# Two chained 3x3 convolutions on one core: row pairs in another order, y stored in 4 KB lines, loads of x issued by ScalarE

## The chip, the cores and the metric

The kernel runs on 1 core of one Trainium2 chip. What counts is the device time of one execution in microseconds. Three runs of the kernel before took 3387.5, 3400.11 and 3404.55 us; their median is 3400.11 us. The engines are named as the profile names them: PE (TensorE, with its weight loads as PEld), DVE (VectorE), ACT (ScalarE), POOL (GpSimd) and SP (SyncE, which issues transfers).

## The reference, cut to what matters

x has the shape 16 x 16 x 512 x 512 (images, channels, rows, columns) in float32. Two layers follow each other. Both normalise over groups of two channels (`_gn`), convolve, and add the result to what came in:

```python
x = x + _L0_conv_ref(_gn(x), L0_conv_w_experts, L0_conv_bias, L0_conv_fc_w, L0_conv_fc_b)
x = x + _L1_conv_ref(_gn(x), L1_conv_weight_int8, L1_conv_scale_weight, L1_conv_bias)
```

In layer 0 each image has its own 3 x 3 kernel: the means of the channels of the normalised image go through a small linear layer and a softmax over three experts, and the three experts' kernels are mixed by that. Its border is a reflection of the image, and its arithmetic is float32:

```python
pooled = x.mean(axis=(2, 3))
routing = jax.nn.softmax(pooled @ fc_w.T + fc_b, axis=1)
kernels = jnp.einsum('bn,noihw->boihw', routing, w_experts)
```

In layer 1 the kernel is fixed and of integers, the input is divided by one scale for the whole tensor (its greatest absolute value over 128), rounded to integers, and the border is zero.

## The kernel before, in words

There are two stages, with a short turn between them. The first takes each image of x through layer 0 and writes the result, y, to a buffer `mid` in device memory. The second reads `mid` chunk by chunk, does layer 1 and writes `out`. The greatest value that the second needs is known only after the whole first stage.

An image is cut into `KC` = 16 chunks of 32 rows. A chunk in SBUF is 128 partitions (two rows x 16 channels, four times) by four row places of 514 columns. Each float32 matmul of the first stage takes 32 or 64 partitions in and writes 32 partitions (two rows of 16 channels) of one PSUM bank of 512 columns. Row pairs that lie within 64 partitions are made in `evens` (line 446), and pairs whose four input rows lie in two other quadrants in `odds` (line 465), which goes over its places twice. One call of `image` on TensorE goes through 16 steps `k`; steps 2d and 2d + 1 make the even and the odd row pairs of chunks 2d and 2d + 1 together, so a pair of steps ends the convolution of two chunks (`conv_done` rises by 24). PSUM holds two such halves, so step `k` waits for ScalarE's copy of step `k` - 2.

What each engine does in the first stage, for image b:

- ScalarE, `evacuate` (lines 376 and 381): copies one half of PSUM into `y[:, k % 2, :]` with a bias, and squares it for the statistics of the second layer. `y` has two places, so a copy waits until the stores of the place's last content have landed (`mid_out`).
- SyncE: `store(b, d, e)` writes a place of `y` to `mid` in eight transfers of 32 rows x 2 x 512 values; `load_x` brings a chunk of the next image into the place that is free. The order is written out in `image` on SyncE: the stores of step 2d, then a wait until the pair of chunks is convolved (line 246), then one load, then the stores of step 2d + 1 (these wait for `y_done`, the copy), and then the second load.
- VectorE, `statistics` (line 602): four instructions on each chunk that has landed, for the next image, four chunks ahead of the convolution's place; between them `greatest` (line 676), a maximum over the squares of a step. After chunk 11, the last to be loaded, `late_means` makes the sums (`spread`, line 625).
- TensorE needs these in step 14: after the first half of its even pairs, `group_means` (line 473) multiplies `spread`. From there a chain over VectorE, GpSimd and ScalarE makes the weights of the next image; step 15 waits for them in `mean_sums` (line 480), and the next image's step 0 uses them. `group_means` also waits for the copy of step 13, and `centres` in step 0 for that of step 15, since they write into these halves of PSUM.

The loops run over two images at a time, since places of x alternate. In the second stage the loads of `mid` and the stores of `out` are issued by SyncE, 256 of 1 MB each. Its convolution is bfloat16: to each chunk twelve matmuls of 128 partitions (line 559) and 24 of 32 x 32 (lines 564 and 574).

## Time and profile before

| | |
|---|---|
| median of three runs | 3400.11 us |
| the profiled execution, its own time | 3411.88 us |
| its span, first to last instruction | 3410.1 us |
| mean granted TensorE clock | 0.966 of full speed |
| busy: PE, DVE, ACT, POOL | 2871.4, 2561.9, 1581.6, 134.0 us |
| DMA queue q1 (all data), share of 16 engines | 89.5% |
| transfers of y to `mid` | 2048 of 128 KB, 4.3 us to landing (median) |
| loads of x | 256 of 1028 KB, 8.1 us to landing (median) |

The first stage ends near 2010 us, and the second takes the rest. Busy shares over the whole span mix these two. What is read below is therefore taken from stretches: the steady first stage from 60 to 1900 us, a stretch of 400 us in the second, and one end of an image (near 397 to 426 us) instruction by instruction. Times of timelines are from the span's start.

### The profile page before, as it was taken

How to read it: one execution, taken by the hardware profiler on the slowest of the kernel's cores; microseconds unless marked ns; L12 is line 12 of the kernel's file. 1: busy time of each engine (PE TensorE's matmuls, PEld its weight loads, DVE VectorE, ACT ScalarE, POOL GpSimd, SP SyncE). 2: the span in 40 equal slices, each digit the busy share in tenths (PEclk: the TensorE clock that was granted, in tenths of full speed). 3: DMA queues.
4: the chain of work that ended last, by engine and by line, in shares of the span. 5: the costliest groups of instructions: out<-in, count | busy, mean ns of one | idle time of the engine just before them, and what ended most of it. 6: DMA issues, size and time to landing. Idle time of an engine off the chain costs nothing.

```text
span 3410.1 us, 112690 instructions
## 1 busy us (share of the span) xinstructions
PE 2871.4 (84%) x46406; PEld 1081.3 (32%) x46406; DVE 2561.9 (75%) x2775; ACT 1581.6 (46%) x1057; POOL 134.0 (4%) x438
## 2 busy tenths in 40 slices
PE   2898898888898888888899968888888888888887
PEld 1333333333333333333333323332222222223222
DVE  7666676666666676676676439999989888988887
ACT  1554555554554554555555544444333333333332
POOL 1000000000000000000000000000000000000000
PEclk9999999999999999999999989999999999999999
DMA  8988898898898898888888767999999999999998
GB/s 306 297 284 263 276 292 266 276 286 260 286 303 272 277 297 262 273 277 288 272 280 297 241 212 300 421 426 406 392 389 391 378 381 381 389 383 382 380 381 325
DMA packets 276853, 1086.81 MB, mean 319 GB/s; under 512 B 45648, under 2 KB 45648, under 8 KB 178128
## 3 DMA queue, kind: packets, MB, share of 16 engines
q1 hardware_dynamic: 276432, 1080.84, 89.5%
q8 instruction: 308, 5.05, 0.6%
q14 instruction: 113, 0.93, 0.1%
HBM read 543.79 MB, written 536.87 MB: 317 GB/s over the span
## 4 chain that ended last, share of the span: by engine, by line
issue 49%; DMA 18%; PE 16%; DVE 9%; POOL 3%; ACT 3%; SPq 1%; DVEq 0%; POOLq 0%; ACTq 0%
DMA xs<-mid 16%; PE acc L559 5%; PE acc L465 5%; DVE xs L799 4%; PE acc L446 4%; DVE y L784 3%; ACT y L412 2%; PE acc L574 1%; PE acc L564 1%; POOL rstd L310 1%; DMA xs<-in_x 1%; POOL diff L305 1%; DVE bn L602 1%; SPq L273 1%; SPq L237 0%
## 5 line engine op out<-in xcount | busy, mean ns | idle before, releaser
L602 DVE BATCH_NORM_STATS2 bn<-xs 128x6 f32<-128x512 f32 x1024 | 631.3, 681 | 522.5 <-DMA xs<-in_x 521.1
L465 PE MATMUL acc<-xs,w 32*32 32x512 f32 x24480 | 925.5, 600 | 94.1 <-PE acc L465 51.4
L412 ACT ACTIVATE y<-xs,q_bias,q_scale 128x2048 f32 x256 | 536.5, 2096 | 837.8 <-DMA xs<-mid 735.5
L559 PE MATMUL acc<-xs,w 128*128 128x512 bf16 x3072 | 741.7, 392 | 168.5 <-DVE xs L799 159.6
L376 ACT ACTIVATE y<-acc,y_bias 128x2048 f32<-128x2048 f32 x256 | 503.6, 1967 | 738.4 <-PE acc L465 395.8
L446 PE MATMUL acc<-xs,w 64*32 64x512 f32 x12192 | 785.5, 624 | 39.8 <-issue 39.4
L799 DVE SCALAR_TENSOR_TENSOR xs<-acc,out_scale,xs 128x1024 f32 (+1 forms) x512 | 641.5, 1279 | 45.3 <-PE acc L574 42.8
L676 DVE TENSOR_REDUCE maxs<-squared 128x2048 f32 (+1 forms) x256 | 581.9, 2273 | 86.2 <-ACT squared L381 76.2
L465 PEld LDWEIGHTS acc<-xs,w 32*32 32x32 f32 x24480 | 396.7, 103 | 607.1 <-issue 537.4
L381 ACT ACTIVATE squared<-y,minus_mean 128x2048 f32<-128x2048 f32 x256 | 513.0, 2004 | 34.1 <-ACT y L376 7.0
L559 PEld LDWEIGHTS acc<-xs,w 128*128 128x128 bf16 x3072 | 285.7, 100 | 622.3 <-issue 308.7
L446 PEld LDWEIGHTS acc<-xs,w 64*32 64x32 f32 x12192 | 244.0, 110 | 500.2 <-issue 497.5
L784 DVE TENSOR_SCALAR y<-y 128x2048 f32<-128x2048 f32 x256 | 313.3, 1224 | 84.5 <-ACT y L412 80.8
L786 DVE TENSOR_SCALAR xs<-y 128x2048 bf16<-128x2048 f32 x256 | 314.9, 1230 | 8.8
L574 PE MATMUL acc<-xs,w 32*32 32x512 bf16 x3024 | 212.5, 376 | 61.8 <-PE acc L564 61.8
L564 PE MATMUL acc<-xs,w 32*32 32x512 bf16 x3024 | 211.9, 378 | 0.0
L574 PEld LDWEIGHTS acc<-xs,w 32*32 32x32 bf16 x3024 | 67.0, 90 | 207.4 <-issue 181.3
L305 POOL TENSOR_TENSOR diff<-xs 128x8 f32<-128x8 f32 x256 | 52.0, 203 | 1695.2 <-DVE bn L602 1690.3
L473 PE MATMUL acc<-spread,cst 128*128 128x48 f32 x32 | 9.1, 377 | 113.7 <-DVE spread L625 113.7
L564 PEld LDWEIGHTS acc<-xs,w 32*32 32x32 bf16 x3024 | 55.8, 90 | 129.4 <-issue 102.2
L386 ACT ACTIVATE expo<-logit 128x3 f32<-128x3 f32 x16 | 3.3, 205 | 196.2 <-DVE logit L647 196.2
L446 PE MATMUL acc<-ends_x,w 64*32 64x512 f32 x96 | 54.4, 709 | 27.1 <-issue 26.0
(91 smaller groups left out, 435.7 us busy)
## 6 DMA issues: line engine op xcount, KB each, us to landing
xs<-in_x SPq DMA_DIRECT2D x256, 1028.0 KB, 8.1
mid<-y SPq DMA_DIRECT2D x2048, 128.0 KB, 4.3
xs<-mid SPq DMA_DIRECT2D x256, 1024.0 KB, 14.3
out<-xs SPq DMA_DIRECT2D x256, 1024.0 KB, 12.4
ends_x<-in_ends SPq DMA_DIRECT2D x16, 257.0 KB, 8.3
squared<-in_w_int SPq DMA_DIRECT2D x1, 864.0 KB, 4.8
cst<-in_consts SPq DMA_DIRECT2D x1, 440.0 KB, 4.7
we<-in_w_experts SPq DMA_DIRECT2D x1, 288.0 KB, 12.0
```

The source lines that it names most:

```text
L376: nc.scalar.activation(y[:, k % 2, :], acc[:, k % 2 * CW:(k % 2 + 1) * CW], ACT.Identity, bias=y_bias[:, odd:odd + 1]).then_inc(y_done, 1)
L381: nc.scalar.activation(squared[:, k % 2, :], y[:, k % 2, :], ACT.Square, bias=minus_mean[:, bass.ds(b, 1)], accum_out=squares[:, bass.ds(n ...
L412: nc.scalar.activation(y[:, u % 2, :], xs[:, j * RING + u, 0:CW], ACT.Identity, scale=q_scale[:, bass.ds(b, 1)], bias=q_bias[:, bass.ds(b, ...
L446: made = nc.tensor.matmul(acc[quadrant((2 * i + q) % G), at:at + W], w32[half, odd, dx * T:(dx + 1) * T], rows[:, dx:dx + W], start=(dx == ...
L465: made = nc.tensor.matmul(acc[quadrant((2 * i + 1 + q) % G), at:at + W], w32[quadrant(r), odd, (3 + dx) * T:(4 + dx) * T], rows[:, dx:dx + W],
L559: nc.tensor.matmul(acc[:, at(a)], w8[:, (3 * a + dx) * P:(3 * a + dx + 1) * P], far(a)[:, dx:dx + W], start=(dx == 0), stop=(dx == 2))
L574: made = nc.tensor.matmul(acc[to, at(a)], w8[r, EDGE + (3 + dx) * T:EDGE + (4 + dx) * T], far(a + 1)[r, dx:dx + W], start=False, stop=(dx ...
L602: last = nc.vector.bn_stats(bn[:, odd, i * G + a, :], rows[:, a, 1:W + 1])
L676: nc.vector.tensor_reduce(out=maxs[:, bass.ds(n, 1)], in_=squared[:, k % 2, :], axis=AX, op=ALU.max).then_inc(range_done, 1)
L784: nc.vector.tensor_scalar(y[:, u % 2, :], y[:, u % 2, :], QMAX, ROUND, ALU.min, ALU.add).then_inc(clipped_done, 1)
L786: nc.vector.tensor_scalar(q16[:, u * G:(u + 1) * G, 1:W + 1], y[:, u % 2, :].rearrange("p (b w) -> p b w", b=G), ROUND - QMAX, ROUND, ALU. ...
L799: nc.vector.scalar_tensor_tensor(out=kept, in0=made, scalar=out_scale[:], in1=kept, op0=ALU.mult, op1=ALU.add).then_inc(out_done, 1)
```

## The change

Three things are changed. First, the row pairs of two chunks lie in another order: in the layout of x that the host makes, in the quadrants and banks that the matmuls write (`evens`, `odds`, `_quadrant`), in the taps and edges of the second convolution, and in the order in which the result is put together. The number of matmuls and their shapes stay. Second, with this order a partition of `y` holds lines of 1024 values that go to `mid` as they are: step 2d is stored by two transfers of 64 rows, and step 2d + 1 by six (two of 32 rows with both lines, four of 32 rows with one), 8 in place of 16 for two chunks. Third, the loads of x of all but the first 20 chunks, and those of `ends_x` after the first two, move from SyncE to ScalarE: there `loads` stands ahead of the copy of step 2d + 1 and issues both loads as soon as the two chunks are convolved.

```diff
-SENT = 8 * 16
+SENT = (2 * 16, 6 * 16)
...
                 def store(b, d, e):

                     sp.wait_ge(y_done, b * KC + (2 * d + e + 1 + AHEAD))
-                    for i in range(2):
-                        for to in range(G):
-                            a = (to - 2 * i - e) % G
-                            rows = slice(to * T, (to + 1) * T)
...
+                    to = mid_pairs[b * (KC // 2) + d]
+                    if e == 0:
+                        for a in range(2):
+                            rows = slice(2 * a * T, 2 * (a + 1) * T)
+                            sp.dma_start(to[:, rows, a * HALF:(a + 1) * HALF].rearrange("h r w -> r h w"),
+                                         y[rows, 0, :].rearrange("r (h w) -> r h w", h=2)).then_inc(mid_out[0], 16)
+                    else:
+                        for q in range(G):
...
                 def image(b, odd, left):
                     for d in range(KC // 2):
                         store(b, d, 0)
-
-                        for c in (2 * d, 2 * d + 1):
-                            if c % 2 == 0:
-                                sp.wait_ge(conv_done, 12 * KC * b + 24 * (d + 1))
...
+                        store(b, d, 1)
...
             def _(act):
+                def load_x(b, i, odd):
+                    act.wait_ge(x_in[i % RING], 16 * (b * (KC // RING) + (i // RING + 1)))
+                    act.sem_inc(load_turn, 1)
+                    c = chunk_of(i)
+                    act.dma_start(xs[:, slot_of(c, odd), :], x[b, c]).then_inc(x_in[i % RING], 16)
+
+                def loads(b, d, odd, left):
+
+                    act.wait_ge(conv_done, 12 * KC * b + 24 * (d + 1))
+                    for c in (2 * d, 2 * d + 1):
+                        if c < KC - LEAD:
+                            load_x(b + 1, c + LEAD, 1 - odd)
+                        elif left > 1:
+                            load_x(b + 2, c - (KC - LEAD), odd)
+                            if c == KC - 1:
+                                act.dma_start(ends_x[:, odd, :, :], ends[b + 2]).then_inc(ends_in[odd], 16)
...
+                        if k % 2 and left > 0:
+                            loads(b, k // 2, odd, left)
                         evacuate(b, k, odd)
...
-                                at = (2 * i + h) * W
-                                made = nc.tensor.matmul(acc[quadrant((2 * i + q) % G), at:at + W], w32[half, odd, dx * T:(dx + 1) * T],
+                                at = (2 * h + i) * W
+                                made = nc.tensor.matmul(acc[quadrant(q), at:at + W], w32[half, odd, dx * T:(dx + 1) * T],
...
+                            for t in range(G):
+                                h, lower = q % 2, t % 2 ^ second
...
+                                at = (G + 2 * (t % 2) + t // 2) * W
+                                made = nc.tensor.matmul(acc[quadrant(2 - 2 * (q // 2) + (h ^ t % 2)), at:at + W],
```

SyncE, kernel before, first pair of chunks in the loop, from the end of the stores of step 2d (line 237) to the second load; the six rows of further stores between the two loads repeat and are left out.

```order
L237 DMA mid<-y 32x2x512
L246 ISA
L210 ISA [waits conv_done]
L213 ISA [waits x_in0]
L213 DMA xs<-in_x 128x2056
L232 REGISTER_ALU
L237 ISA [waits y_done]
L237 DMA mid<-y 32x2x512
...
L213 ISA [waits x_in1]
L213 DMA xs<-in_x 128x2056
```

The second load stands behind eight stores, which wait for a copy by ScalarE.

SyncE, changed kernel, the same pair of chunks: the stores of step 2d are line 238, and those of step 2d + 1 lines 245 and 249.

```order
L238 ISA [waits y_done]
L238 DMA mid<-y 64x2x1024
L238 ISA
L238 DMA mid<-y 64x2x1024
L233 REGISTER_ALU
L245 ISA [waits y_done]
L245 DMA mid<-y 32x2x1024
L249 ISA
L249 DMA mid<-y 32x1024
```

No load is left in this queue, and no wait for `conv_done`.

ScalarE, changed kernel, between the squares of step 2d (line 401) and the copy of step 2d + 1 (line 396); before, the wait for `mid_out1` followed the squares at once.

```order
L401 ACTIVATE squared,squares<-y,minus_mean 128x2048
L383 ISA
L376 ISA [waits conv_done]
L379 ISA [waits x_in0]
L379 DMA xs<-in_x 128x2056
L379 ISA [waits x_in1]
L379 DMA xs<-in_x 128x2056
L394 REGISTER_ALU
L395 ISA [waits mid_out1]
L396 ACTIVATE y<-acc,y_bias 128x2048 [waits conv_done]
```

Both loads now stand next to each other, and the copy of step 2d + 1 behind them.

## Rows read from the trace of the kernel before

**Rows 1.** Busy time by stretch: first stage, an image's end, second stage; columns first
```profile
core 0: us, PE busy (x) PEld busy (x) DVE busy (x) ACT busy (x) POOL busy (x), PEclk, DMA share, GB/s
300.00:420.00 120.00, 101.55 (x2104) 37.76 (x2112) 75.19 (x92) 60.87 (x45) 4.76 (x17) 0.95 0.85 269
...
415.70:422.50 6.80, 6.77 (x77) 2.55 (x85) 4.38 (x12) 0.00 (x0) 3.94 (x7) 0.54 0.94 336
...
2300.00:2700.00 400.00, 328.56 (x2694) 117.45 (x2692) 362.36 (x299) 155.76 (x75) 0.00 (x0) 0.99 1.00 392
```

**Rows 2.** Groups of instructions from 60 to 1900 us; columns in the first line
```profile
line engine op names shapes xcount | busy us, mean ns | idle before us <-releasers
L465 PE MATMUL acc<-xs,w 32*32 32x512 f32 x22950 | 867.3, 601 | 86.5 <-PE acc L465 47.6 <-issue 34.1 <-DVEq L671 2.6
L446 PE MATMUL acc<-xs,w 64*32 64x512 f32 x11465 | 741.9, 626 | 38.7 <-issue 38.3 <-ACT y L376 0.3
L602 DVE BATCH_NORM_STATS2 bn<-xs 128x6 f32<-128x512 f32 x960 | 591.8, 681 | 520.9 <-DMA xs<-in_x 519.6 <-DVE y_bias L670 0.2
...
L446 PE MATMUL acc<-ends_x,w 64*32 64x512 f32 x95 | 53.9, 710 | 27.1 <-issue 26.0 <-DVE base_mean L664 1.1
...
L473 PE MATMUL acc<-spread,cst 128*128 128x48 f32 x30 | 8.5, 374 | 60.7 <-DVE spread L625 60.7
```

**Rows 3.** Timeline of PE at an image's end; columns in the first line
```profile
start us, us, engine line op out<-in xcount [idle before <-releaser]
395.95 1.07 PE L465 MATMUL acc<-xs,w 32*32 32x512 f32 x10 [1.68 <-issue]
396.95 5.38 PE L446 MATMUL acc<-xs,w 64*32 64x512 f32 x96
...
406.15 3.40 PE L465 MATMUL acc<-xs,w 32*32 32x512 f32 x96 [0.45 <-PE acc L465]
409.48 2.82 PE L446 MATMUL acc<-xs,w 64*32 64x512 f32 x48
415.73 0.66 PE L473 MATMUL acc<-spread,cst 128*128 128x48 f32 x2 [3.43 <-DVE spread L625]
...
416.68 5.36 PE L446 MATMUL acc<-xs,w 64*32 64x512 f32 x48
...
425.35 0.54 PE L480 MATMUL acc<-sums_of_x,w 128*32 128x3 f32 x12
```

**Rows 4.** Timeline of SP's issues in the same stretch
```profile
397.41 0.38 SPq L213 DMA_DIRECT2D xs<-in_x  x1
399.33 5.49 SPq L237 DMA_DIRECT2D mid<-y  x8
405.07 0.38 SPq L213 DMA_DIRECT2D xs<-in_x  x1
```

**Rows 5.** Timeline of DVE in the same stretch
```profile
403.12 2.47 DVE L602 BATCH_NORM_STATS2 bn<-xs 128x6 f32<-128x512 f32 x4 [4.12 <-DMA xs<-in_x]
405.50 2.27 DVE L676 TENSOR_REDUCE maxs<-squared 128x2048 f32 x1
...
409.17 0.22 DVE L613 SCALAR_TENSOR_TENSOR st_early<-st_early 128x1 f32<-128x1 f32 x1
411.60 2.47 DVE L602 BATCH_NORM_STATS2 bn<-xs 128x6 f32<-128x512 f32 x4 [2.21 <-DMA xs<-in_x]
```

**Rows 6.** Timeline of ACT in the same stretch
```profile
409.90 1.97 ACT L376 ACTIVATE y<-acc,y_bias 128x2048 f32<-128x2048 f32 x1 [3.10 <-PE acc L465]
```

**Rows 7.** Issues on SP by line: duration in ns min/median/max, first and last start; landing
```profile
L213 SPq DMA_DIRECT2D xs<-in_x x256: 340/384/2604, 3.6 to 1871.9; - x128
...
DMA to landing us min/median/max: 4.8/8.1/15.0
...
L216 SPq DMA_DIRECT2D ends_x<-in_ends x16: 531/554/1979, 38.2 to 1785.5; - x16
```

**Rows 8.** Waits of the whole span: who waited for whom, us, times, longest
```profile
PE acc L465 <- ACT y L376: 1.2, 1, 1.2
```

More of the change, by code:

```diff
@@ L455, in odds @@
                         for q in range(G):
-                            for i in range(2):
-                                for lower in range(2):
-                                    h = lower ^ second
-                                    r = (2 * i + 1 + lower) % G
-                                    c, place = 2 * d + h, q
-                                    if r == 0:
-                                        c, place = (c, q + 1) if q < G - 1 else (c + 1, 0)
-                                    rows = rows_of(c, odd)[quadrant(r), place, :] if c < KC else ends_x[quadrant(0), odd, 1, :]
-                                    at = (G + 2 * i + h) * W
-                                    made = nc.tensor.matmul(acc[quadrant((2 * i + 1 + q) % G), at:at + W],
-                                                            w32[quadrant(r), odd, (3 + dx) * T:(4 + dx) * T], rows[:, dx:dx + W],
-                                                            start=(second == 0 and dx == 0), stop=(second == 1 and dx == 2))
-                                    if dx == 2:
-                                        made.then_inc(conv_done if second else firsts_done, 1)
+                            for t in range(G):
+                                h, lower = q % 2, t % 2 ^ second
+                                pair = q // 2 * G + t + lower
+                                c = 2 * d + h + pair // (2 * G)
+                                r = 2 * (pair // 2 % 2) + 1 - lower
+                                place = pair % (2 * G) // G * 2 + pair % 2
+                                rows = rows_of(c, odd)[quadrant(r), place, :] if c < KC else ends_x[quadrant(0), odd, 1, :]
+                                at = (G + 2 * (t % 2) + t // 2) * W
+                                made = nc.tensor.matmul(acc[quadrant(2 - 2 * (q // 2) + (h ^ t % 2)), at:at + W],
+                                                        w32[quadrant(r), odd, (3 + dx) * T:(4 + dx) * T], rows[:, dx:dx + W],
+                                                        start=(second == 0 and dx == 0), stop=(second == 1 and dx == 2))
+                                if dx == 2:
+                                    made.then_inc(conv_done if second else firsts_done, 1)
                 def group_means(b):
@@ L562, in conv1 @@
                         for a in range(G):
-                            r, to = quadrant((a + 2) % G), quadrant(a)
+                            r, to = quadrant(_quadrant(h if a else 1 - h, (a - 1) % G, 3)), quadrant(_quadrant(h, a, 0))
                             made = nc.tensor.matmul(acc[to, at(a)], w8[r, EDGE + dx * T:EDGE + (dx + 1) * T], far(a - 1)[r, dx:dx + W],
@@ L843, in _second_conv @@
     weights = np.zeros((G, T, TAPS1), kernels.dtype)
-    for a in range(G):
-        for dx in range(3):
-            for into in range(G):
-                for step, tile in ((0, own), (-1, above), (1, below)):
-                    if 0 <= into + step < G:
-                        first = (3 * a + dx) * P + (into + a) % G * T
-                        weights[(into + step + a) % G, :, first:first + T] = tile[:, dx * T:(dx + 1) * T]
+    for h in range(2):
+        for a in range(0, G, 2):
+            for dx in range(3):
+                for into in range(G):
+                    for step, tile in ((0, own), (-1, above), (1, below)):
+                        if 0 <= into + step < G:
+                            first = (3 * (2 * h + a // 2) + dx) * P + _quadrant(h, a, into) * T
+                            weights[_quadrant(h, a, into + step), :, first:first + T] = tile[:, dx * T:(dx + 1) * T]
     weights[:, :, EDGE:EDGE + 3 * T] = above
@@ L875, in _image @@
     import numpy as np
-    a = a.reshape(B, KC, G, 2, C, G, W)
-    pairs = [a[:, :, (j + i) % G, :, :, i, :] for i in range(G) for j in range(G)]
+    a = a.reshape(B, KC // 2, 2, G, 2, C, G, W)
+    pairs = [a[:, :, h, _quadrant(h, i, j), :, :, i, :] for h in range(2) for i in range(G) for j in range(G)]
     return np.ascontiguousarray(np.stack(pairs, axis=2).transpose(0, 4, 1, 2, 3, 5)).reshape(B, C, H, W)
```

47 lines of the change are left out of this document (25 added, 22 removed).

## The prediction, made blind

> **What bounds the kernel now.** I read the busy times by stretch first. In the first stage TensorE is busy for 101.55 of 120 us, VectorE for 75, ScalarE for 61, and the DMA engines for 0.85 of it at 269 GB/s; in the second the DMA share is 1.00 at 392 GB/s and VectorE is busy for 362 of 400 us [rows 1]. The change does nothing to the loads, stores and VectorE work of the second stage, so its time stands. In the first stage TensorE is the bound, and the question is what it waits for. The groups of instructions from 60 to 1900 us tell: the matmuls of the odd pairs have 86.5 us of idle time before them, those of the even pairs 38.7 and 27.1, and `group_means` (line 473) has 60.7 us, all of it until VectorE's `spread` [rows 2]. That stretch has 15 ends of an image (30 records, two to each), so TensorE waits there for 60.7 / 15 = 4.05 us on the mean. The rest is mostly "issue", TensorE's own supply of instructions, and the turn between the two passes of an odd step; the change touches neither.
>
> Then I followed one end of an image. The convolution of chunks 10 and 11 ends at 395.95 + 1.07 = 397.02 us [rows 3]. SyncE issues the first load (call it A) at 397.41, then eight stores that take 5.49 us, and the last load of the next image (B) at 405.07, 7.66 us after A [rows 4]. VectorE sits idle for 4.12 us until A is there and starts its statistics at 403.12, 5.7 us after the issue; it then has the maximum and the early means until 409.17 + 0.22 = 409.39, and is idle for 2.21 us more until B is there, at 411.60 [rows 5]. TensorE is ready for `group_means` at 409.48 + 2.82 = 412.30 and starts it at 415.73, 4.13 us after the last statistics began [rows 3]. So the chain that ends last is: end of the pair, load, statistics, `spread`, TensorE. VectorE waits for loads for 520.9 us in this stretch altogether [rows 2], but only at these 15 places does TensorE wait for VectorE's statistics.
>
> **The change part by part.** *The loads on ScalarE.* Both are issued when the pair is convolved. One issue took 384 ns on SyncE (median), so B goes out about 0.4 us after A, and no longer 7.66 us. If A lands as in the end that I followed, its statistics start at 403.1 as now. B's can start when VectorE is through with the early means, at 409.4, unless B takes over 11 us, against a median of 8.1 and a greatest of 15.0 [rows 7]. `group_means` then starts at 409.4 + 4.13 = 413.5 in place of 415.73, and TensorE waits 1.2 us in place of 3.43. The mean end waits 4.05 us now, longer than this one, in which A was there 5.7 us after its issue, against 8.1 for the median load. In the kernel before a load can stand behind eight stores in its queue; in the change it stands behind none, and the two transfers of the even step are issued long before it. So I let every end become like the one followed, an estimate: 15 x (4.05 - 1.2) = 43 us gained. The bounds are nothing (A lands as late as the median, see the rivals) and 60.7 us (no wait left).
>
> *What follows the wait.* After its idle 3.43 us TensorE runs the next 48 even matmuls in 5.36 us, while the 48 before took 2.82 [rows 3]: the granted clock is 0.54 on the mean there [rows 1], so mostly the lower of its two levels, 1.2 in place of 2.4 GHz. A shorter wait may keep the clock. I count nothing for it, as the next thing that TensorE needs, the mixed weights in `mean_sums`, comes 425.35 - 415.73 = 9.6 us after `group_means` began, and at full clock TensorE fills only about 0.95 + 2.82 + 3.40 = 7.2 us of that: the chain over the other engines is then the later one, and moves as a whole with `spread`. If it is not, up to 15 x (5.36 - 2.82) = 38 us more come back.
>
> *What the issues cost ScalarE.* Its copy of an odd step now stands behind two issues, 0.77 us. A copy takes 1.97 us and began 0.35 us after the pass before it ended, at 406.15 + 3.40 = 409.55 [rows 3, 6], so it now ends 3.1 us after. The next odd step needs it 5.38 us later, the length of an even step [rows 3]: covered with 2.3 us to spare, and until now TensorE has waited for a copy once, for 1.2 us [rows 8]. Two places are tighter. `group_means` needs the copy of step 13, which would end at 409.55 + 3.1 = 412.6, before `spread` at 413.5: covered. `centres`, after the first half of an image's step 0, needs the copy of step 15, ahead of which there is also the load of `ends_x` (554 ns) [rows 7]: it ends 0.35 + 0.77 + 0.55 + 1.97 = 3.6 us after the image, and TensorE gets there after 2.75. That is 0.9 us at each end of an image. About 7 of the 15 are the loop's way back, where TensorE has an idle 26.0 us in sum for "issue" [rows 2], 3.7 us each, which covers it. The other 8 cost 7 us. ScalarE has the time: 61 of 120 us busy.
>
> *The stores.* 8 issues in place of 16 relieve SyncE, on which nothing but the loads waited. Lines of 4 KB in place of 2 KB can bring the DMA engines nearer to the second stage's 392 GB/s; half of the bytes are stores, so the share would fall from 0.85 to about 0.77 at best. No TensorE row waits for a store, so I count nothing either way; it is part of why A should not be late. *The order of row pairs.* Count and shapes of the matmuls stay. In an even step two neighbours now write the same quadrant of 32 partitions in two banks. In an odd step of the kernel before, two neighbours already do, and 96 records take 3.40 us there, less for each than in an even step (5.38 us for 96). I take nothing. As bounds, from the mean times of the two forms, 626 and 601 ns: 4% of 742 us, 30 us either way [rows 2].
>
> The sum: -43 + 7 = -36 us. Against the profiled execution's own 3411.88 us that is 3376; its span is 3410.1, and it is 12 us above the median of the runs shown. What is compared is the median, so 3400.11 - 36 = **3364 us**. A measurement of this kernel can tell about 0.5%, 17 us, from no change.
>
> **The rivals.** *The loads are no sooner there.* A, B and the store of the odd step share the same 16 engines, now from two queues. If A lands after the median 8.1 us, its statistics start near 397.4 + 8.1 + 0.3 = 405.8, those of B 6.3 us later, at 412.1, and `group_means` at 416.2: a wait of 3.9 us, as good as the mean of 4.05. Then 15 x 0.15 = 2 us are gained and 7 lost: 3405. For it speaks that A's median is 8.1; against it, that A took 5.7 us in the end followed, where the odd step's stores were only issued from 399.33 on, and that in the change they come no earlier. The Trainium skill, in "DMA: Bandwidth & Descriptors", section "Issuing engines are not separate DMA queues", says that transfers started by different engines run on the same 16 engines and interleave, and that spreading them saves only the sequencer's time, usually small. By that rule this rival is what happens. The trace speaks half against it: the sequencer's time is 5.49 us for eight stores [rows 4], which is not small beside a load.
>
> *ScalarE's issues are slow.* SyncE's issue of a load took up to 2604 ns [rows 7]. On ScalarE the wait is paid by the copy behind it. With the two issues at 4 us in sum, `group_means` waits for the copy of step 13, until 3.6 us after it is ready (gain 7 us), `centres` waits 4.1 us at 8 ends (33 us), and each of the other odd steps, about 105 in these images, begins 0.94 us late (99 us): 3400 + 125 = 3525. It decides from about 2.9 us for the two on, against 0.77 by the median.
>
> *The order costs TensorE*, by the bound above: 3364 + 30 = 3394. *More comes back*: all of the 60.7 us, and some of the clock: 3400 - 61 - 25 + 7 = 3321. That the change does not do what it says can be ruled out from the order of instructions: both loads stand side by side on ScalarE, and their wait for the load four earlier is for one issued two pairs before.
>
> **How the numbers follow.** The forecast has 0.55, more coming back 0.13, no sooner loads 0.16, the order of row pairs 0.07 (either sign, so half of it faster), slow issues 0.09. Faster by over 0.5% (below 3383) takes the first two and a part of the fourth: 0.71; within 0.5% is the third and the rest of the fourth: 0.19; slower: 0.10. The range reaches from 3315, with the bounds of the wait and part of the clock, to 3406, past the rival in which the loads are no sooner there.
>
> **What would show it.** In the profile after: the idle time before `group_means` falls from 60.7 to about 20 us in the same stretch; VectorE's idle time before its last statistics of an image goes; both loads start within 1 us of each other; two issues on ScalarE take about 0.8 us; the idle time before `centres` rises by about 7 us; 96 even matmuls still take 5.4 us; the second stage is as long as before. The prediction is wrong if a load takes over 8 us from ScalarE's queue, if ScalarE's issues block, if TensorE's idle time moves to "issue", or if the second stage changes.

## The result, and the profile after

The changed kernel takes 3385.59 us (median of 20 runs, 3371.63 to 3408.3) against 3399.28 us for the kernel before beside it: a ratio of 0.996, with a 95% interval from 0.9941 to 0.998. It is 14 us faster, where 36 were forecast; a gain of 0.4% is the outcome "within 0.5%", to which the prediction gave 0.19.

| | before | after |
|---|---|---|
| profiled execution: span | 3410.1 us | 3382.4 us |
| first output step of the second stage (VectorE) begins at | 2041.85 us | 2011.11 us |
| last one begins at | 3403.17 us | 3375.51 us |
| queue share: stores of y and the rest / loads of x (60 to 1900 us) | 85.3% together | 45.1% / 40.3% |

So the whole gain lies in the first stage (with the turn behind it): 30.7 us there, and 3.1 us lost in the second (1361.3 against 1364.4 us). The profile before was taken in an execution 12 us above its median and that after in one at its median, so some of the 30.7 us are the execution's. This one pair of profiles therefore can't show where the other 22 of the 36 us went; the experiments below have to.

Groups of instructions of the changed kernel from 60 to 1900 us, the answer to [rows 2] (odd pairs, even pairs, `mean_sums`, `centres`, `group_means`, statistics on VectorE):

```profile
L486 PE MATMUL acc<-xs,w 32*32 32x512 f32 x23334 | 905.8, 604 | 85.7 <-PE acc L486 47.1 <-issue 37.3
L468 PE MATMUL acc<-xs,w 64*32 64x512 f32 x11678 | 736.8, 610 | 33.7 <-issue 33.0
...
L501 PE MATMUL acc<-sums_of_x,w 128*32 128x3 f32 x192 | 8.5, 173 | 20.9 <-DVEq L681 20.9
L506 PE MATMUL acc<-base_mean,cst 32*128 32x1 f32 x32 | 6.4, 268 | 8.6 <-ACT y L396 8.6
L494 PE MATMUL acc<-spread,cst 128*128 128x48 f32 x30 | 6.3, 291 | 16.0 <-ACT y L396 12.0 <-DVE spread L648 3.8
...
L625 DVE BATCH_NORM_STATS2 bn<-xs 128x6 f32<-128x512 f32 x960 | 591.1, 680 | 484.2 <-DMA xs<-in_x 482.2 <-DVE y_bias L693 0.2
```

The wait of `group_means` falls from 60.7 to 16.0 us (about 20 were forecast), but three quarters of what is left is for ScalarE's copy, no longer for `spread`. What does not move is "issue" before the two passes: 37.3 + 33.0 = 70.3 us, against 34.1 + 38.3 = 72.4 before [rows 2]. "Issue" is idle time for which the profile shows no wait on another engine or a transfer. The prediction reads it as TensorE's own supply of instructions, and the text below calls it the supply waits; that is a reading, as no row ties such a wait to the loading of instructions.

The timeline of one end of an image, the answer to [rows 3 to 6]:

```profile
392.76 1.07 PE L486 MATMUL acc<-xs,w 32*32 32x512 f32 x10 [1.92 <-issue]
...
393.76 7.08 PE L468 MATMUL acc<-xs,w 64*32 64x512 f32 x96
394.23 1.56 ACTq L379 DMA_DIRECT2D xs<-in_x  x2
...
399.84 2.48 DVE L625 BATCH_NORM_STATS2 bn<-xs 128x6 f32<-128x512 f32 x4 [8.35 <-DMA xs<-in_x]
...
406.15 2.48 DVE L625 BATCH_NORM_STATS2 bn<-xs 128x6 f32<-128x512 f32 x4
...
408.11 2.81 PE L468 MATMUL acc<-xs,w 64*32 64x512 f32 x48
...
409.96 1.97 ACT L396 ACTIVATE y<-acc,y_bias 128x2048 f32<-128x2048 f32 x1 [4.65 <-issue]
410.01 0.23 DVE L648 TENSOR_SCALAR spread<-cst,st 128x16 f32<-128x16 f32 x1
...
412.06 0.42 PE L494 MATMUL acc<-spread,cst 128*128 128x48 f32 x2 [1.15 <-ACT y L396]
...
412.59 2.81 PE L468 MATMUL acc<-xs,w 64*32 64x512 f32 x48
...
419.83 0.51 PE L501 MATMUL acc<-sums_of_x,w 128*32 128x3 f32 x12 [1.06 <-DVEq L681]
```

Load A is there 5.6 us after its issue (399.84 - 394.23; forecast 5.7), VectorE has no idle time before the last statistics, and these begin 11.9 us after the issue (forecast 409.4 - 397.4 = 12.0). But the even pass of the step before takes 7.08 us in place of 5.38 (the granted clock is 0.76 over it, against 1.00), behind an idle 1.92 us for "issue" (1.68 before). The 48 even matmuls behind `group_means` take 2.81 us, where they took 5.36 at half the clock.

### The profile page after: what moved, and what is told of

Its sections match the earlier page's. It is cut to its first block, busy times and chain, and to the rows that moved or that the text cites. A ratio compares the mean times of both kernels' runs of the same rounds, so it can differ in the third digit from the quotient of the medians.

```text
span 3382.4 us, 109952 instructions
## 1 busy us (share of the span) xinstructions
PE 2899.7 (86%) x46406; PEld 1082.2 (32%) x46406; DVE 2553.1 (75%) x2775; ACT 1573.5 (47%) x1057; POOL 133.5 (4%) x438
## 4 chain that ended last, share of the span: by engine, by line
issue 52%; DMA 17%; PE 14%; DVE 9%; POOL 3%; ACT 3%; SPq 1%; DVEq 0%; POOLq 0%; ACTq 0%
DMA xs<-mid 16%; PE acc L582 5%; DVE xs L822 4%; PE acc L486 4%; DVE y L807 3%; PE acc L468 3%; ACT y L434 2%; POOL rstd L313 1%; PE acc L597 1%; PE acc L587 1%; POOL diff L308 1%; DMA xs<-in_x 1%; DVE bn L625 1%; SPq L276 1%; DVE xs L809 0%
## 5 line engine op out<-in xcount | busy, mean ns | idle before, releaser
L486 PE MATMUL acc<-xs,w 32*32 32x512 f32 x24480 | 950.5, 603 | 90.9 <-PE acc L486 50.2
L582 PE MATMUL acc<-xs,w 128*128 128x512 bf16 x3072 | 767.1, 402 | 146.9 <-DVE xs L822 138.1
L468 PE MATMUL acc<-xs,w 64*32 64x512 f32 x12192 | 766.1, 609 | 34.5 <-issue 33.8
```

The costliest lines, as they stand in the source:

```text
L468: made = nc.tensor.matmul(acc[quadrant(q), at:at + W], w32[half, odd, dx * T:(dx + 1) * T], rows[:, dx:dx + W], start=(dx == 0), stop=(dx ...
L486: made = nc.tensor.matmul(acc[quadrant(2 - 2 * (q // 2) + (h ^ t % 2)), at:at + W], w32[quadrant(r), odd, (3 + dx) * T:(4 + dx) * T], rows ...
L582: nc.tensor.matmul(acc[:, at(a)], w8[:, tap:tap + P], far(a)[:, dx:dx + W], start=(dx == 0), stop=(dx == 2))
```

## The experiments

Each kernel was timed beside the kernel before. Not all ran on one chip, so the ratios are what compares best (0.001 is 3.4 us). "Apart" is the old place of the two loads, "paired" is side by side when the two chunks are convolved, on the engine named. In 5 to 7, 9 to 11 and 13 to 18 one part is changed without those that fit it, so values of `out` lie in other rows or are other values; in 15 most of x is not loaded.

| | loads | stores | rest | median us | ratio, 95% interval |
|---|---|---|---|---|---|
| change | paired, ScalarE, ahead of copy | new | new | 3385.59 | 0.996, 0.9941 to 0.998 |
| 1 | apart, SyncE | new | new | 3389.04 | 0.9965, 0.9936 to 0.9994 |
| 2 | paired, ScalarE, ahead of copy | old | old | 3356.96 | 0.986, 0.9829 to 0.9892 |
| 3 | paired, SyncE | new | new | 3358.49 | 0.9862, 0.9823 to 0.99 |
| 4 | paired, ScalarE, behind copy | new | new | 3377.13 | 0.9929, 0.9898 to 0.996 |
| 5 | as the change | new | second convolution's edges old | 3365.99 | 0.9908, 0.9877 to 0.994 |
| 6 | as the change | new | first convolution's places old | 3383.43 | 0.9938, 0.9914 to 0.9961 |
| 7 | as the change | old | new | 3371.47 | 0.9901, 0.9868 to 0.9934 |
| 8 | paired, SyncE | old | old | 3306.7 | 0.9735, 0.9699 to 0.977 |
| 9 | as 8 | old | second convolution's edges new | 3320.55 | 0.9745, 0.9726 to 0.9764 |
| 10 | as 8 | old | first convolution's places new | 3303.37 | 0.9696, 0.9676 to 0.9717 |
| 11 | as 8 | new | old | 3346.75 | 0.9824, 0.9804 to 0.9843 |
| 12 | paired, ScalarE, behind copy | old | old | 3291.94 | 0.9672, 0.9649 to 0.9694 |
| 13 | as 8 | 4 KB lines, 16 transfers | old | 3422.17 | 1.005, 1.0022 to 1.0078 |
| 14 | as 8 | 2 KB lines, 8 transfers | old | 3373.61 | 0.9901, 0.9864 to 0.9938 |
| 15 | as 8, 64 of 2056 columns | new | old | 3201.71 | 0.9387, 0.9347 to 0.9427 |
| 16 | as 12 | new | old | 3363.29 | 0.9872, 0.9833 to 0.9912 |
| 17 | as 8 | old | 9, edges in another sequence | 3319.26 | 0.9733, 0.9704 to 0.9762 |
| 18 | as 8 | old | 9, blocks of weights by the old index | 3314.03 | 0.9728, 0.97 to 0.9756 |

**1 and 2: the two halves of the change alone.** Number 1 leaves the loads on SyncE:

```diff
             def _(act):
-                def load_x(b, i, odd):
...
-                        if k % 2 and left > 0:
-                            loads(b, k // 2, odd, left)
```

> The order of row pairs and the stores in lines of 4 KB as in the change, the loads of x on SyncE at their old places. Theory 1 (the change gains by the wait at group_means and gives part of it back to ScalarE's copies, which now stand behind the loads): B still stands behind six transfers, so only a part of the wait goes; idle before group_means 40 to 50 us, 5 to 8 us faster than before. Theory 2 (two queues of data slow TensorE's supply of instructions): the same time as here under theory 1, since there is one queue. Theory 3 (the order of row pairs or the long lines cost TensorE something): slower than before by 10 us or more.

Number 2 is the kernel before with nothing but the loads moved:

```diff
             def _(act):
+                def load_x(b, i, odd):
...
+                        if k % 2 and left > 0:
+                            loads(b, k // 2, odd, left)
```

> The kernel before with the loads of x moved to ScalarE alone: old order of row pairs, sixteen transfers of 2 KB lines. Theory 1 and theory 2: like the change, 10 to 15 us faster than before, with about 8 us of idle time before centres and 12 before group_means, ended by ScalarE's copy. Theory 3: 10 us or more faster than the change, so 24 us faster than before.

The stores and the order alone gain 12 us, the loads alone (1 - 0.986) x 3400 = 48. Both together gain 14: the halves do not add up. Something in the new stores or the new order takes back about 34 us (0.996 - 0.986) once the loads stand side by side. Of the theories, 3 comes nearest for number 2, with half of the gain, but it had number 1 slower than before.

**3 and 4: the place on ScalarE.** Number 3 keeps the change but issues both loads on SyncE, ahead of the stores of the odd step; number 4 puts ScalarE's loads behind its copy:

```diff
                 def evacuate(b, k, odd, left):
...
                                          bias=y_bias[:, odd:odd + 1]).then_inc(y_done, 1)
+                    if k % 2 and left > 0:
+                        loads(b, k // 2, odd, left)
```

> The changed kernel with both loads side by side on SyncE, issued when the pair is convolved, ahead of the stores of the odd step; nothing on ScalarE. Theory 1: B is as early as in the change and the copies are not late: idle before centres near 0, before group_means 5 us or less; 10 to 15 us faster than the change, 25 to 30 faster than before. Theory 2: the same, and besides it the idle time of TensorE put down to issue falls by 20 us or more against the change.

> The changed kernel with ScalarE's two loads behind the copy of the odd step and ahead of its squares. Theory 1: the copies are not late, the loads 2 us later: idle before centres near 0; 10 us faster than the change. Theory 2: two queues remain, so the same time as the change.

On SyncE the change is 33 us better (0.9862 against 0.996), and behind the copy some 11 us (0.9929; the intervals overlap). Theory 1 has the waits right: `centres` waits for no copy in either, and `group_means` waits 2.4 and 0.7 us. Theory 2's fall of 20 us in the supply waits is 14 in number 3 (56.2 us). So with the new stores ScalarE's queue costs the change some tens of us. How much of that is the copy behind two issues is not shown, as the intervals of 3 and 4 overlap too.

**5 to 7: what takes it back.** Each undoes one part of the change. In 5 the second convolution takes its edges from the old quadrants (and the blocks of weights of its full matmuls by the old index), in 6 the first convolution writes the old ones, in 7 `store` is the old one:

```diff
-                            r, to = quadrant(_quadrant(h if a else 1 - h, (a - 1) % G, 3)), quadrant(_quadrant(h, a, 0))
+                            r, to = quadrant((a + 2) % G), quadrant(a)
```

```diff
-                                at = (2 * h + i) * W
-                                made = nc.tensor.matmul(acc[quadrant(q), at:at + W], w32[half, odd, dx * T:(dx + 1) * T],
+                                at = (2 * i + h) * W
+                                made = nc.tensor.matmul(acc[quadrant((2 * i + q) % G), at:at + W], w32[half, odd, dx * T:(dx + 1) * T],
```

```diff
-SENT = (2 * 16, 6 * 16)
+SENT = (8 * 16, 8 * 16)
```

> The changed kernel with the second convolution's taps and edge quadrants as they stood before, so that its small matmuls read and write the quadrants of the old order (its layout of y is still the new one, so the values of out are those of other rows). Theory 4, the new order of row pairs costs time in the second stage, where the granted clock of the changed kernel is lower: the second stage falls from 1365 to about 1351 us, its granted clock comes back to about 0.98, and the time to about 3372. Rival, the second stage's length has nothing to do with the edges: second stage 1365, time 3385 as the changed kernel. Neither expects anything of the first stage.

> The changed kernel with the quadrants, banks and order of the first convolution's matmuls as they stood before (layout of x, stores and loads are the new ones, so values of y lie in other rows). Theory 3, the new places of the matmuls cost TensorE in the first stage: the first stage is 10 to 25 us shorter, 3360 to 3375. Rival, Theory 5, the 4 KB stores beside loads from ScalarE's queue cost it: no change, 3385. For both the second stage stays at about 1365 us.

> The changed kernel with the 16 transfers of y in lines of 2 KB of the kernel before (they go to the places of the old order, so rows of mid are exchanged). Theory 5, the 8 transfers in lines of 4 KB, beside loads from ScalarE's queue, hold up the loads or TensorE's supply of instructions: first stage at least 10 us shorter, 3375 or less; then the idle time before the matmuls of both passes falls. Theory 3, the places of the matmuls cost it: no change, 3385, or some us more as SyncE issues twice as many stores. For both the second stage stays at about 1365 us.

The second convolution's part is worth 18 us (0.9908 against 0.996), the stores 20 (0.9901), and the places of the first convolution are not told from nothing (0.9938, the intervals overlap). 18 + 20 = 38 closes the gap of 34. Theory 4 holds (the second stage of number 5 has a granted clock of 0.99, that of the change 0.95), and theory 3 falls. Theory 5 was right on the time and in part on the place: with the old stores the supply waits before the two passes fall to 14.2 us, but TensorE waits 38.7 + 42.5 + 17.7 + 17.0 = 116 us for ScalarE's copies, 95 more than in the change. The first stage of that profile is 10 us shorter, in an execution 6 us above its median. So the rows of waits do not add up to the 20 us; the even passes also run faster there (706.4 us busy for 11712 matmuls, against 736.8 for 11678).

**8: both loads side by side on SyncE, nothing else changed.**

```diff
-                            if c % 2 == 0:
+                            if c % 2 == 1:
                                 store(b, d, 1)
```

> The kernel before with one edit: both loads of a pair of chunks are issued side by side by SyncE when the pair is convolved, ahead of the stores of the odd step, and nothing on ScalarE. The loads' place alone is what counts (my prediction's step): about 43 us gained at the wait of group_means and none lost at centres, 3350 to 3360; and 3335 to 3345 if the stores' queue does not slow the second load. If ScalarE's queue was what helped in the run with the loads alone: 3390 to 3400.

It takes 3306.7 us, 90 us less than before (0.9735) and better than any theory said. More than the wait of `group_means` has gone:

```profile
L465 PE MATMUL acc<-xs,w 32*32 32x512 f32 x24294 | 935.7, 608 | 77.1 <-PE acc L465 51.9 <-issue 22.7 <-DVEq L671 2.1
L446 PE MATMUL acc<-xs,w 64*32 64x512 f32 x12120 | 736.9, 606 | 6.5 <-issue 6.2
...
L473 PE MATMUL acc<-spread,cst 128*128 128x48 f32 x30 | 7.0, 320 | 24.1 <-DVE spread L625 24.1
```

"Issue" before the passes is 22.7 + 6.2 = 28.9 us, against 72.4 before and 70.3 in the change. That is a part of TensorE's idle time that my prediction set aside.

**9 to 12: one part at a time on that base.** Number 9 has the new edges and the new weights of the second convolution, 10 the new places of the first, 11 the stores of the change; 12 is number 2 with the loads behind the copy, by the diff of number 4.

> The kernel before with both loads side by side on SyncE (3306.7 us in the run before, second stage 1353 us), and of the change only the new order in the second convolution: its taps and the quadrants of its edge matmuls (the layout of y is the old one, so values of out are those of other rows). Theory 4, the new edge quadrants cost time in the second stage: second stage about 1365, time 3319 to 3326. Rival, only the first stage makes the change's loss and the difference of the second stages was chance: 3307.

> The kernel before with both loads side by side on SyncE, and of the change only the quadrants, banks and order of the first convolution's matmuls (layout of x and stores are the old ones, so values of y lie in other rows). Theory 3, the new places cost TensorE: 15 to 35 us more than 3307, in the first stage. Rival, they cost nothing (the prediction): 3307.

> The kernel before with both loads side by side on SyncE, and of the change only the stores: eight transfers in lines of 4 KB (with the old places of the matmuls, so rows of mid are exchanged). Theory 5, the longer lines hold up something of the first stage: 20 to 35 us more than 3307, in the first stage, with more idle time before the matmuls of the passes. Rival, the stores are free (the prediction): 3307, or less as SyncE issues half as many.

> The kernel before with the loads issued by ScalarE, now behind the copy of step 2d + 1 and ahead of the squares. With the loads ahead of the copy it took 3357, 50 us more than with both loads on SyncE, and TensorE waited for ScalarE's copies for 123 us in the stretch 60 to 1900 us. Theory A, those copies wait because two issues and their waits stand ahead of them: 3310 to 3330. Theory B, they wait because the stores of y come late (SyncE issues them almost without a gap while the loads run from another queue): 3350 to 3360.

9, 10 and 11 ran on one chip. The places cost nothing (3303.37, and 3306.7 without them on another chip), so number 10 serves as the base there: the edges cost 3320.55 - 3303.37 = 17 us, the stores 43. Against number 8 itself the ratios give 3 us for the edges, with intervals that overlap, and 30 for the stores, clear of them. So the size of the edges' cost leans on number 10, on number 5 (18 us) and on the second stage, where their share lies. Number 10 and number 9 from 2200 to 3200 us, by stretch (the granted clock is the third number from the end):

```profile
2200.00:3200.00 1000.00, 795.21 (x6568) 291.94 (x6660) 898.40 (x741) 387.45 (x185) 0.00 (x0) 0.99 1.00 389
```

```profile
2200.00:3200.00 1000.00, 815.06 (x6489) 295.95 (x6579) 885.11 (x731) 383.22 (x183) 0.00 (x0) 0.95 0.99 384
```

and by groups, the full matmuls and VectorE's output step, number 10 and number 9:

```profile
L558 PE MATMUL acc<-xs,w 128*128 128x512 bf16 x2128 | 502.0, 385 | 160.1 <-DVE xs L798 159.2 <-issue 0.6
...
L798 DVE SCALAR_TENSOR_TENSOR xs<-acc,out_scale,xs 128x1024 f32 x370 | 461.6, 1278 | 11.6 <-PE acc L573 10.1
```

```profile
L561 PE MATMUL acc<-xs,w 128*128 128x512 bf16 x2097 | 525.8, 402 | 140.4 <-DVE xs L801 138.5 <-issue 1.8
...
L801 DVE SCALAR_TENSOR_TENSOR xs<-acc,out_scale,xs 128x1024 f32 x365 | 456.7, 1278 | 42.0 <-PE acc L576 41.4
```

With the new edges the granted clock is 0.95 on the mean in place of 0.99 (more of the time at 1.2 and less at 2.4 GHz), a full matmul takes 402 in place of 385 ns, VectorE waits 41.4 in place of 10.1 us for it, and the transfers run at 384 in place of 389 GB/s: 1.3% of some 1350 us, 17 us. By the output steps' rows of the timelines, the stage is 1343 to 1357 us long in the ten experiments with old edges and 1359 to 1367 in the nine kernels with new ones, 12 us more on the mean; the granted clock from 2200 to 3200 us is 0.97 to 0.99 in the ten and 0.95 or 0.96 in the nine. The kernel before itself is an exception in its one profile: 1361 us at 0.98. So against that profile the change loses only 3 us in the second stage, and the cost of the edges is shown between the experiments.

The stores' share lies in the first stage. Number 11:

```profile
L476 PE MATMUL acc<-xs,w 32*32 32x512 f32 x23895 | 937.9, 608 | 78.8 <-PE acc L476 47.3 <-issue 30.7
L457 PE MATMUL acc<-xs,w 64*32 64x512 f32 x11904 | 734.6, 603 | 22.7 <-issue 21.9
...
L484 PE MATMUL acc<-spread,cst 128*128 128x48 f32 x30 | 6.3, 292 | 2.5 <-DVE spread L636 2.5
```

Here `group_means` hardly waits any more (2.5 us against 24.1 in number 8), and yet the kernel is slower. The supply waits are 52.6 us in place of 28.9. That is about half of what the two passes lose: busy and idle time together are 42.5 ns a matmul in place of 41.7 in the odd pairs and 63.6 in place of 61.3 in the even ones, 48 us over the stretch. The other half lies inside the passes, where no row names a wait.

Number 12, which leaves nothing of the computation out, is the fastest of these: 3291.94 us, 0.9672 of the kernel before. Theory A was right, and the gain is larger than it said. Number 2 and number 12, even pairs, `mean_sums`, `centres` or `group_means`, and ScalarE's copy:

```profile
L456 PE MATMUL acc<-xs,w 64*32 64x512 f32 x11752 | 708.7, 609 | 40.4 <-ACT y L384 39.8 <-issue 0.3
...
L490 PE MATMUL acc<-sums_of_x,w 128*32 128x3 f32 x192 | 9.7, 179 | 53.2 <-ACT y L384 44.9 <-DVEq L668 8.3
L495 PE MATMUL acc<-base_mean,cst 32*128 32x1 f32 x32 | 6.3, 265 | 20.5 <-ACT y L384 20.5
...
L483 PE MATMUL acc<-spread,cst 128*128 128x48 f32 x30 | 6.3, 290 | 17.7 <-ACT y L384 17.7
...
L384 ACT ACTIVATE y<-acc,y_bias 128x2048 f32<-128x2048 f32 x246 | 482.7, 1962 | 762.6 <-DMA mid<-y 364.4 <-issue 255.1 <-PE acc L456 72.0
```

```profile
L475 PE MATMUL acc<-xs,w 32*32 32x512 f32 x24480 | 954.6, 608 | 73.1 <-PE acc L475 49.7 <-issue 20.1 <-DVEq L681 2.2
L456 PE MATMUL acc<-xs,w 64*32 64x512 f32 x12192 | 725.4, 600 | 7.7 <-issue 4.1 <-ACT y L384 3.4
...
L490 PE MATMUL acc<-sums_of_x,w 128*32 128x3 f32 x192 | 9.2, 176 | 33.9 <-DVEq L668 28.8 <-ACT y L384 5.0
L483 PE MATMUL acc<-spread,cst 128*128 128x48 f32 x30 | 6.4, 296 | 11.4 <-DVE spread L635 10.2 <-ACT y L384 1.2
...
L384 ACT ACTIVATE y<-acc,y_bias 128x2048 f32<-128x2048 f32 x256 | 503.5, 1967 | 672.0 <-PE acc L475 395.1 <-PE acc L456 160.8 <-DMA mid<-y 114.1
```

With the loads ahead of the copy TensorE waits 39.8 + 44.9 + 20.5 + 17.7 = 122.9 us for copies, and the copies 364.4 us for stores; behind it 3.4 + 5.0 + 1.2 us and 3.3 more before an image's first matmuls, and 114.1. A late copy makes its stores late, and late stores the copy that needs their place of `y`: that fits these rows, but the chain was not followed store by store.

**13 to 16: what it is in the stores.** On the base of 11, number 13 cuts the transfers into 16 of 128 KB, of 16 or 32 partitions each, and keeps lines of 4 KB, 14 keeps 8 transfers and breaks the lines to 2 KB, 15 takes nearly all bytes of the loads away; 16 is number 12 with the new stores.

```diff
-                            rows = slice(2 * a * T, 2 * (a + 1) * T)
+                            for p in range(4):
+                                rows = slice((4 * a + p) * T // 2, (4 * a + p + 1) * T // 2)
```

```diff
+                    to = mid_pairs[b * (KC // 2) + d, e].rearrange("(r s) c -> r (s c)", s=2).rearrange("r (g a w) -> r g a w", g=4, a=2)
+                    lines = y[:, e, :].rearrange("r (g w) -> r g w", g=4)
...
+                            sp.dma_start(to[:, :, a, :], lines[2 * a * T:2 * (a + 1) * T]).then_inc(mid_out[0], 16)
```

```diff
-                    sp.dma_start(xs[:, slot_of(c, odd), :], x[b, c]).then_inc(x_in[i % RING], 16)
+                    sp.dma_start(xs[:, slot_of(c, odd), 0:n], x[b, c, :, 0:n]).then_inc(x_in[i % RING], 16)
```

> The kernel with side by side loads on SyncE and the change's stores (3347 us), with its 8 stores cut into 16: the lines stay 4 KB, most transfers have half the partitions (rows of mid are exchanged, as in that run). Theory L, the 4 KB lines cost: about 3347. Theory N, few transfers, issued in one go, cost: about 3307.

> The same kernel with 8 stores of the same partitions and bytes, but to places of mid where each line of 2 KB stands alone, so that no line of 4 KB can form (values of mid lie in other places). Theory L: about 3307, and 16 us or more less idle time before the matmuls of the even pairs. Theory N: about 3347.

> The kernel with side by side loads on SyncE and the change's stores (3347 us), where each load in the loops brings 64 columns of a chunk in place of 2056 (the rest of the chunk keeps values of an earlier one, so later images are computed from these). Theory 5, transfers of data hold up TensorE's supply of instructions: the idle time for issue before the matmuls of both passes (22 and 31 us in 60 to 1900 us) falls to a third or less, and the first stage is 60 us or more shorter, of which about 30 are waits for loads at the ends of images. Rival, the supply has nothing to do with the transfers: these idle times stay, and only the waits for loads go, 30 us at most.

> The kernel before with the loads issued by ScalarE behind its copy (3291.94 us), and of the change only the stores in lines of 4 KB (with the old places of the matmuls, so rows of mid are exchanged). If the stores cost what they cost with the loads on SyncE, 40 us: about 3332. If they cost more here, as the change with its loads behind the copy suggests (3377, of which 14 for the edges): 3350 to 3363. If they are free: 3292.

Theories L and N both fall: neither shorter lines (3373.61) nor more transfers (3422.17) bring the 43 us back; both make it worse. "Issue" before the two passes is 40.0 + 22.9 = 62.9 us in 14 and 32.3 + 15.2 = 47.5 in 13, where besides the copies wait 457.4 us for stores. Number 15 settles the other question:

```profile
L476 PE MATMUL acc<-xs,w 32*32 32x512 f32 x24480 | 875.0, 598 | 62.0 <-PE acc L476 53.4 <-issue 4.4 <-DVEq L682 4.3
L457 PE MATMUL acc<-xs,w 64*32 64x512 f32 x12192 | 741.1, 601 | 7.6 <-issue 6.8
```

With nearly all of the loads' bytes gone the supply waits are 4.4 + 6.8 = 11.2 us in place of 52.6, and the odd passes themselves run faster: 875.0 us busy for 24480 matmuls against 937.9 for 23895. So transfers of data hold up TensorE, between the passes and inside them. By which path is not shown. Number 16 is the arrangement nearest to the change, and the stores cost most in it, 0.9872 - 0.9672 = 68 us:

```profile
L486 PE MATMUL acc<-xs,w 32*32 32x512 f32 x23367 | 926.8, 605 | 95.7 <-issue 48.3 <-PE acc L486 46.0
L467 PE MATMUL acc<-xs,w 64*32 64x512 f32 x11712 | 729.5, 603 | 27.1 <-issue 26.6
```

The supply waits are 74.9 us, against 24.2 in number 12. What it is in the new stores that does this stays open.

**17 and 18: what it is in the edges.** On the base of 9, number 17 goes over the same edge matmuls in another sequence, and 18 lets each row pair's full matmuls take a block of weights of their own, by the old index, from the weights packed in the new order:

```diff
-                        for a in range(G):
+                        for a in (0, 2, 1, 3):
```

```diff
-                            tap = (3 * (2 * h + a // 2) + dx) * P
+                            nc.tensor.matmul(acc[:, at(a)], w8[:, (3 * a + dx) * P:(3 * a + dx + 1) * P], far(a)[:, dx:dx + W],
```

> The kernel with the new edges alone (3320.55 us, granted clock 0.95 in the second stage), with the same edge matmuls gone over in the order 0, 2, 1, 3 of the row pairs in place of 0, 1, 2, 3, so that two neighbours never write the same quadrant of 32 partitions (values of out are those of other rows, as in that run). Theory Q, neighbours that write one quadrant are what lowers the clock: clock back to 0.98 or more in the second stage, 3305 to 3310. Rival, the quadrants that are read or the sum of the work matter, not neighbours: clock 0.95, 3320.

> The same kernel with the weights of the full matmuls taken as before, a block for each row pair in place of one for two neighbours, and the new edges (values of out do not fit). Theory D, full matmuls that follow each other with the same weights are what lowers the clock: back to 0.98 or more, 3307. Rival, the edges do it: 0.95, 3320.

Both rivals hold, theories Q and D fall: the granted clock stays at 0.96 and 0.95, and the stage at 1364 us. Number 5 and number 18 have the same packed weights and the same index, and in the second convolution only the quadrants of the edges differ. From 2200 to 3200 us, number 5 and number 18:

```profile
2200.00:3200.00 1000.00, 801.17 (x6606) 293.74 (x6697) 903.37 (x745) 389.54 (x186) 0.00 (x0) 0.99 1.00 391
```

```profile
2200.00:3200.00 1000.00, 820.48 (x6499) 297.51 (x6588) 885.98 (x732) 382.66 (x183) 0.00 (x0) 0.95 0.99 384
```

So it is the quadrants that the edge matmuls read and write, whatever their sequence; which of these, and why the clock falls, stays open.

## Why the prediction was wrong in its size

- *The loads side by side gain 43 us at `group_means`.* Right: 60.7 - 16.0 = 44.7 us, and the chain followed came within 0.1 us (A in 5.6, last statistics 11.9 us after the issue).
- *What follows the wait, "I count nothing for it".* The reasoning held in the main. The clock comes back (the 48 matmuls behind `group_means` take 3.3 us on the mean of the 15 ends, 4.8 before), and the chain to the mixed weights is then the later one: `mean_sums` waits for them at all 15 ends, 20.9 us in place of 12.7 at 9. But the chain does not move quite as a whole: from `group_means` to `mean_sums` it is 8.5 us on the mean in place of 9.3, so some 13 us come back that the sum left out.
- *The two issues and `centres`.* Two issues took 1.0 to 1.6 us in the timeline in place of 0.77, and `centres` waits 8.6 us (forecast 7). *"The copy of step 13 ... covered"* failed by a little: in the timeline the copy ended 411.93 - 408.19 = 3.7 us after its pass, not 3.1, and that pass ended 14.4 us after the pair of chunks, not 12.5, behind the slow pass of 7.08 us. `spread` came as forecast, so `group_means` waits 12.0 us for copies. Behind the copy the change gains some 11 us (the intervals overlap). That the other copies are *"covered with 2.3 us to spare"* held in the change, but not with the old stores, where standing behind the issues costs 64 us (number 2 against 12). Largest there is a place that the prediction left out: `mean_sums` waits 44.9 us for copies. The reading *"once, for 1.2 us"* went by the matmuls; in the kernel before, the weight loads of `mean_sums` already waited for a copy at all 15 ends, 18.6 us in sum, hidden behind the matmuls.
- *"Lines of 4 KB ... No TensorE row waits for a store, so I count nothing either way."* **This step failed.** In the change the stores cost 20 us (number 7), on the other bases 43 and 68. No matmul waits for a store by the rows; what moves are the supply waits, which I had set aside with *"the change touches neither"*. In the change they do stay (70.3 against 72.4), but not because nothing touches them: they fall from 72.4 to between 24 and 32 us where the loads are paired, the stores are the old ones and no copy is late, and stay between 53 and 75 with the new ones. That they depend on the loads' bytes is shown by number 15. These waits are only a part of what the stores cost (about half of what the passes lose in number 11); the rest lies inside the passes, and what it is in the stores stays open.
- *"The order of row pairs ... I take nothing"*, and *"the change does nothing to the loads, stores and VectorE work of the second stage, so its time stands."* **This failed too.** For the first convolution nothing is right (number 10). In the second stage the new edges cost 17 to 18 us (numbers 5 and 9, the latter against 10), though only 3 us against the one profile of the kernel before. That size was inside my bound of 30 us, but I had drawn the bound on the first stage. The stage is at 0.99 or more of its transfers, and I took it that TensorE could not matter there.
- *The sum.* -48 for the loads alone (forecast -36), +20 for the stores, +18 for the edges: -10, against -14 measured. That the loads alone come near to the forecast is luck: in number 2 the supply waits fall by 61 us, which I had at nothing, and TensorE waits 122.9 us for copies, where I had 7.
- *The rivals.* Loads that are no sooner there would have given 3405 and left the wait near 60; the wait fell. ScalarE's issues are not slow (1.0 to 1.6 us for two, where it would have taken 2.9). The order of row pairs does cost, but in the second stage and not in the passes for which I had drawn 3394. The Trainium skill, in "DMA: Bandwidth & Descriptors", section "Issuing engines are not separate DMA queues", has transfers of several engines share the same 16 and the gain of another engine usually small. As to the engine the runs agree: of the 112 us that number 12 gains, 90 come on SyncE too (number 8). But the place in the order of issues is worth those 90 us here.

## What to carry to other kernels

Idle time that a trace puts down to no other engine ("issue") is no constant: ask of every edit to transfers what it does to it. A load that a compute engine issues belongs behind the instruction whose result others wait for, not ahead of it. Where one edit has several parts, time each alone and on a second base: here the loads alone were worth 112 us behind the copy, and the parts that came with them took most of it back (number 4 keeps 24).

## What the runs showed of the hardware that I had not expected

- Idle time of TensorE that the profile puts down to no other engine ("issue") depends on data transfers: 52.6 us before the two passes of the first stage (number 11), 11.2 when the loads bring 64 of 2056 columns (number 15).
- Fewer and larger stores with longer lines were worse: 8 transfers with lines of 4 KB cost 43 us against 16 with 2 KB (numbers 11 and 10), at a DMA share of 0.86 for 287 GB/s against 0.88 for 292. The Trainium skill, in "DMA: Bandwidth & Descriptors", section "Rules for kernel authors", advises to coalesce many small transfers into one large one, and calls those under 64 KB mostly overhead. For these stores of 128 KB the runs speak on both sides: with the same 4 KB lines 8 transfers are 75 us better than 16 (numbers 11 and 13), but 16 with 2 KB lines are better than either.
- The same number of matmuls of the same shapes, with other quadrants in 24 small ones of 36, lowers the granted clock of the second stage from 0.99 to 0.95 (numbers 5 and 18, 10 and 9), and its transfers from 389 to 384 GB/s (10 and 9).
